# Turning the halves of h by transposing DMAs instead of TensorE, in the last stage of a fused layer

## The diff under test

For tiles 0 to 13 each half of h goes from `hhl` to `hT` by one transposing DMA that SyncE issues as soon as the half is written. Tiles 14 and 15 are turned by TensorE as before, but VectorE copies all their low halves. ScalarE now copies the turned x1 of tiles 2 and up. The writers of `hhl` wait until the transfer that read the buffer has landed. SyncE also issues the stores of the output, in the same queue.

```diff
+BY_DMA = NT - 2
...
+            def turn_h(t, a):
+
+                sp.wait_ge((hh_done, hl_done)[a], t + 1)
+                ge(sp, down, t - 1)
+                sp.dma_start_transpose(hT[t % 2][:, a], hhl[t % 2][:, a]).then_inc(hT_landed[a][t % 2], 16)
+
+            for t in range(-2, NT):
+                if t + 2 < BY_DMA:
+                    for a in range(2):
+                        turn_h(t + 2, a)
+                if t >= 0:
+                    sp.wait_ge(zo_done, t + 1)
+                    sp.dma_start(out[t * P:(t + 1) * P, :], zo[t % 2]).then_inc(out_stored[t % 2], 16)
...
-                if exists(t - 2, NT):
+                if exists(t - 2, NT) and t - 2 >= BY_DMA:
                     for a in range(2):
-                        ge(pe, hT_sb[a], t - 2)
+                        ge(pe, hT_sb[a], t - 2 - BY_DMA)
...
-                        pe.wait_ge(hT_sb[a], t - 1)
+                        if t - 2 < BY_DMA:
+                            pe.wait_ge(hT_landed[a][u], 16 * ((t - 2) // 2 + 1))
+                        else:
+                            pe.wait_ge(hT_sb[a], t - 1 - BY_DMA)
...
                 def copy_hT(a):
-                    if exists(t - 2, NT):
+                    if exists(t - 2, NT) and t - 2 >= BY_DMA:
...
-                    ge(act, hT_ready, 2 * (t - 2))
+                    if t - 3 >= 0:
+                        act.wait_ge(hT_landed[0][nu], 16 * ((t - 3) // 2 + 1))
                     act.activation(hhl[nu][:, 0], hid[nu], ACT.Copy, scale=inv[:, nu:nu + 1]).then_inc(hh_done, 1)
...
+                if exists(t + 1, NT) and t != 0:
+                    act.wait_ge(x1T_ready, t + 2)
+                    ge(act, up, t)
+                    act.activation(x1T[nu].rearrange("p a k t -> p (a k t)"), x1Tp, ACT.Copy).then_inc(x1T_sb, 1)
...
-                if exists(t + 1, NT) and not begun:
+                if exists(t + 1, NT) and t < 0:
                     copy_x1T(t + 1, nu)
-                if late(t) and exists(t - 2, NT):
+                if exists(t - 2, NT) and t - 2 >= BY_DMA:
...
                     dve.wait_ge(hh_done, t)
+                    if t - 3 >= 0:
+                        dve.wait_ge(hT_landed[1][nu], 16 * ((t - 3) // 2 + 1))
```

More of the change, by code:

```diff
@@ L235, in layer @@
         hT_sb = [sem("hT_high_sb"), sem("hT_low_sb")]
+        hT_landed = [[sem(f"hT_{name}_landed{u}") for u in range(2)] for name in ("high", "low")]
         down, z_done, stats2 = sem("down"), sem("z_done"), sem("stats2")
@@ L446, in _ @@
             spread_reciprocals(B * KT - 1, B * KT)
-            for t in range(NT):
-                sp.wait_ge(zo_done, t + 1)
-                sp.dma_start(out[t * P:(t + 1) * P, :], zo[t % 2]).then_inc(out_stored[t % 2], 16)
+            def turn_h(t, a):
[9 more added lines that the diff above has]
+                    sp.dma_start(out[t * P:(t + 1) * P, :], zo[t % 2]).then_inc(out_stored[t % 2], 16)
             for u in range(2):
@@ L730, in copy_hT @@
                 def copy_hT(a):
-                    if exists(t - 2, NT):
-                        act.wait_ge(hT_ready, 2 * (t - 2) + (a + 1))
+                    if exists(t - 2, NT) and t - 2 >= BY_DMA:
+                        act.wait_ge(hT_ready, 2 * (t - 2 - BY_DMA) + (a + 1))
                         ge(act, down, t - 3)
@@ L920, in one @@
                     dve.tensor_tensor(hid[u], silu, gu[:, F:2 * F], ALU.mult).then_inc(hid_done, 1)
-                if exists(t + 1, NT) and not begun:
+                if exists(t + 1, NT) and t < 0:
                     copy_x1T(t + 1, nu)
-                if late(t) and exists(t - 2, NT):
-                    dve.wait_ge(hT_ready, 2 * (t - 2) + 2)
+                if exists(t - 2, NT) and t - 2 >= BY_DMA:
+                    dve.wait_ge(hT_ready, 2 * (t - 2 - BY_DMA) + 2)
                     dve.wait_ge(down, t - 3)
```

## What the kernel has to compute

```python
x = layernorm(x + attention(x))                 # 2 x 1024 tokens, 256 wide, 16 heads with RoPE
gu = x @ ternary(w_gate_up).T                   # 256 -> 2048
gate, up = split(gu)
h = silu(gate) * up                             # 1024 wide
hn = h / sqrt(mean(h * h) + eps)
x = layernorm(x + hn @ ternary(w_proj).T)       # 1024 -> 256
```

## Baseline

| | before |
|---|---|
| median of 3 runs (lowest to highest) | 574.37 us (573.91 to 574.47) |
| the profiled execution, its time | 573.86 us |
| its span in the profile | 572.1 us |
| TensorE busy over the span | 544.4 us (95%) |
| VectorE busy | 478.0 us (84%) |
| ScalarE busy | 416.2 us (73%) |
| share of the 16 DMA engines that hardware queue 1 used | 24.3% |
| L598, transposes of h | 256, 16.9 us busy |
| L734, ScalarE copies of the turned h | 29, 28.2 us busy, 1020 ns each |
| L884, VectorE copies of the turned x1, 445 to 565 us | 14, 5.8 us busy, 418 ns each |
| DMA of 384 KB, SBUF to DRAM, issue to landing | 5.0 us |

### Its profile

How to read it: one execution, slowest core, us unless ns; L and a number is a source line. 1 busy time by engine, 2 the same in 40 slices (tenths; PEclk the granted TensorE clock), 3 DMA queues, 4 the chain that set the end, 5 groups by cost and what they waited for, 6 DMA issues and landing times.

```text
span 572.1 us, 9445 instructions
## 1 busy us (share of the span) xinstructions
PE 544.4 (95%) x3156; PEld 219.8 (38%) x3156; DVE 478.0 (84%) x873; ACT 416.2 (73%) x726; POOL 210.6 (37%) x406
## 2 busy tenths in 40 slices
PE   8975999999999999999999999999999899999994
PEld 3343522333323333333333333333233366666654
DVE  3997999898998988989989889898834488888865
ACT  6444646878878788788787887887787666666672
POOL 0666601254343432533334425310621133333322
PEclk9997999999999999999999999999999999999999
DMA  8969604202302212023021130304100010000001
GB/s 279 354 156 239 158 16 152 63 7 61 66 6 61 44 28 62 7 61 65 9 60 40 31 63 6 62 8 99 33 7 11 13 32 21 19 20 20 20 18 38
DMA packets 25648, 36.00 MB, mean 63 GB/s; under 512 B 5504, under 2 KB 19200, under 8 KB 25600
## 3 DMA queue, kind: packets, MB, share of 16 engines
q1 hardware_dynamic: 25600, 35.41, 24.3%
HBM read 24.45 MB, written 8.52 MB: 58 GB/s over the span
## 4 chain that ended last, share of the span: by engine, by line
PE 84%; DVE 9%; issue 3%; ACT 2%; DMA 1%; POOL 1%; POOLq 0%; DVEq 0%; ACTq 0%; SPq 0%
PE psum L522 22%; PE psum L508 21%; PE psum L493 19%; PE psum L581 8%; PE psum L610 5%; PE psum L569 2%; PE psum L479 2%; PE psum L598 2%; DVE mx L825 2%; DVE resid L805 2%; DVE probs L805 1%; DMA stage<-nmT 1%; PE psum L469 1%; PE psum L460 1%; ACT probs L734 1%
## 5 line engine op out<-in xcount | busy, mean ns | idle before, releaser
L825 DVE TENSOR_REDUCE mx<-psum 128x1 f32<-128x512 f32 x512 | 320.3, 683 | 36.3 <-PE psum L493 34.4
L758 ACT ACTIVATE probs<-psum 128x512 f32<-128x512 f32 x512 | 273.8, 596 | 74.9 <-PE psum L508 73.5
L493 PE MATMUL psum<-stage 96*128 96x512 bf16 x512 | 192.1, 382 | 7.3 <-DVE mx L825 3.6
L508 PE MATMUL psum<-stage 99*128 99x512 bf16 x512 | 192.4, 382 | 1.8 <-ACT probs L758 1.6
L522 PE MATMUL psum<-probs,vst 128*32 128x512 f32 x1024 | 140.5, 605 | 0.0
L508 PEld LDWEIGHTS psum<-stage 99*128 99x128 bf16 x512 | 49.4, 97 | 149.8 <-ACT probs L758 94.3
L493 PEld LDWEIGHTS psum<-stage 96*128 96x128 bf16 x512 | 49.6, 98 | 70.8 <-DVE mx L825 38.8
L581 PE MATMUL psum<-wT,stage 128*128 128x512 bf16 x256 | 58.2, 379 | 1.4 <-ACT osb L718 0.8
L1046 POOL TENSOR_TENSOR tq<-tsign 128x512 bf16<-128x512 bf16 x12 | 13.9, 1156 | 73.3 <-ACT tsign L768 73.3
L522 PEld LDWEIGHTS psum<-probs,vst 128*32 128x32 f32 x1024 | 20.7, 108 | 45.4 <-ACT probs L758 33.8
L1078 POOL TENSOR_SCALAR ve<-mv 128x1 f32<-128x1 f32 x16 | 6.4, 401 | 85.1 <-DVE mv L943 85.1
(11 more groups left out here) (88 smaller groups left out, 561.3 us busy)
## 6 DMA issues: line engine op xcount, KB each, us to landing
stage<-qk_parts SPq DMA_DIRECT2D x32, 192.0 KB, 3.6
stage<-qk_parts SPq DMA_DIRECT2D x32, 128.0 KB, 4.0
qk_parts<-part SPq DMA_DIRECT2D x8, 384.0 KB, 5.0
qk_parts<-wT SPq DMA_DIRECT2D x8, 384.0 KB, 4.7
early<-x_t SPq DMA_DIRECT2D x4, 512.0 KB, 8.2
attn<-w_gu SPq DMA_DIRECT2D x1, 2048.0 KB, 14.1
stage<-qk_parts SPq DMA_DIRECT2D x32, 64.0 KB, 4.0
resid<-x SPq DMA_DIRECT2D x2, 1024.0 KB, 7.0
```

The lines of the kernel that those rows point to most:

```text
L493: pe.matmul(scores[turn_of(m)], qst[0:KROWS, kk, h, t * P:(t + 1) * P], kst[0:KROWS, kk, h, half * CH:(half + 1) * CH], start=True, stop=T ...
L508: pe.matmul(scoresT[bank_of(i, m)], kst[0:KROWS + MROWS, kk, h, key * P:(key + 1) * P], qst[0:KROWS + MROWS, kk, h, c * CH:(c + 1) * CH], ...
L758: act.activation(probs[:, m % 8, :], scoresT[bank_of(i, m)], ACT.Exp, scale=SCALE).then_inc(exp_done, 1)
L825: dve.tensor_reduce(mx[:, h, c // 2, c % 2:c % 2 + 1], scores[turn_of(m)], AX_X, ALU.max).then_inc(sc_used, 1)
```

## A guess before measuring

TensorE set the pace at 7.24 us a tile; after the change VectorE would, at about 6.5 us. The gain, 0.74 us times 14 tiles, 10.4 us, less some tenths, gave 564.5 us, range 561 to 590 us.

## Timing with the edit

Run time went down by 0.95%.

| | before | changed |
|---|---|---|
| median | 574.14 us (572.25 to 574.47, 4 runs) | 568.07 us (567.78 to 568.88, 4 runs) |
| ratio to before, with 95% interval | | 0.9905 [0.9891, 0.9919] |
| the profiled execution, its time | 573.86 us | 567.78 us |
| its span | 572.1 us | 566.0 us |
| last stage, start of the gate and up matmuls of one tile to the next, mean of ten | 7.24 us | 6.64 us |

By the medians the change makes the kernel 6.07 us faster. The ratio, 0.9905, puts the gain at 0.95%, about 5.5 us.

The account below looks back on a forecast made before the run.

Parts of the forecast that it names:

- TensorE's slot of 0.89 us leaves: Last stage: without the 16 transposes of h, 0.89 us a tile, TensorE alone would need 6.35 us instead of 7.24 us.
- The transposing DMAs land in time: Transfers of h before the down projection: estimated 4.1 us for 256 KB, low half has 5.5 us, 1.4 us to spare.
- The way to a slower kernel: Transposing DMAs need 4 us or more of queue each, without overlap: 8 us a tile, about 585 us; chance of slower 0.38.
- The copy of the turned x1 is 0.35 us of VectorE's load: VectorE, between product for hid and low half of h: loses this copy, about 0.35 us, besides its 0.43 us wait.
- ScalarE gains a copy of about 0.4 us: ScalarE, per tile: loses two copies of about 1 us, gains one of about 0.4 us, stays far from the limit.
- VectorE takes over at 6.46 to 6.5 us a tile: Last stage: VectorE's 7.24 less 0.78 us becomes the limit, 6.46 us; gain 0.74 us times 14 tiles, 10.4 us.
- Some tenths go to the fill and the end: Around the steady tiles: some tenths of the 10.4 us gain go to the fill and first tile turned by TensorE again.

## Afterwards

### Why the prediction was right, and where it was off

The forecast was 564.5 us, 9.9 us faster, with 561 to 590 us as range. Measured were 568.07 us, 6.07 us faster. The direction holds and the size was too large.

The main cause of the gain: TensorE, which set the pace at 7.24 us a tile, no longer turns h (0.89 us a tile), and ScalarE, freed from 1.94 us of copies a tile, can copy the turned x1 in time. Both are needed. With the DMA transposes alone the kernel took 573.98 us, ratio to before 1.0017; with the copy on ScalarE alone 587.78 us, ratio 1.0243; with both 0.9905. Tiles took 7.10, 8.34 and 6.64 us in these three, and 7.24 us before. The tile did not fall to the 6.34 us that TensorE needs, since TensorE and VectorE hand work to each other both ways.

Point by point:

- **TensorE's slot of 0.89 us leaves, so that engine alone would need 6.35 us a tile.** Right: the fast tiles of the changed kernel take 6.34 us, and with part of VectorE's work left out nearly all of them do.
- **The transposing DMAs land in time: estimate 4.1 us for 256 KB, with 5.5 us to spare for the low half.** Right, and the estimate was high: they landed in a median of 3.1 us, and in the steady part none took more than 3.9 us. The way to a slower kernel, transfers that need 4 us or more of the queue each and set 8 us a tile, did not come: each held SyncE's queue for 1.24 us (median). With the transfers of tiles 2 to 13 left out a tile still took 6.64 us. Only the first turned tile held TensorE, by 1.04 us in the profile of the changed kernel; there the slowest transfer took 7.2 us to land. The Trainium skill, page "Advanced Engine Details and Errata", section on the X-bar transpose, says that transposing DMAs on this chip are as fast as plain ones; the trace agrees as far as it goes, with 3.1 us for 256 KB beside 3.7 us for plain loads of 192 KB and 4.9 us for plain stores of 384 KB; these plain ones have DRAM at one end and run in the attention part, and no run has a plain transfer of 256 KB inside SBUF.
- **The copy of the turned x1 is 0.35 us of VectorE's load.** This step had the wrong kind of cost. The copy stood behind the product for hid, which waits for the tile's last gate and up matmul, and TensorE's down projection waits for the copy. Put back on VectorE it cost 0.46 us a tile (7.10 against 6.64 us) and took the whole gain, while VectorE still waited 0.34 us a tile for TensorE. In the kernel before, the transposes of h covered this wait: taken away alone they could bring the tile from 7.24 to 7.10 us and no further. That the copy's place in VectorE's order is the reason is read from this trace; another place in that order was not tried.
- **ScalarE gains a copy of about 0.4 us and stays far from the limit.** The copy took 0.58 us, and the rest is right: ScalarE was busy for 38.9 of 70 us in the steady part.
- **VectorE takes over at 6.46 to 6.5 us a tile, 0.74 us gained times 14.** This is the term that was mis-sized. The larger of the two queues was taken, as if the other only waited. VectorE's own turn was even shorter than forecast, 6.34 us where it did not wait for TensorE, and 0.42 us of that is a wait for GpSimd. But TensorE (6.34 us) and VectorE hand work to each other both ways: the gate and up product one way, the low half of x1 the other. Once around this loop takes 13.20 us for two tiles. Tiles of 6.34 and 6.86 us alternate, 6.64 us in the mean of ten. With VectorE's operation on the low half of h cut to half its columns the tile fell to 6.38 us. So twelve tiles gave 0.61 us each, 7.34 us, where 0.74 us would have given 8.9 us.
- **Some tenths go to the fill and the end.** Too little. Of the 14 steps with a tile turned by DMA only twelve gained in full. The fill lost 0.36 us. The last of the 14 gained 0.32 us, since the down projection of tile 14 waits for ScalarE's copy of its turned high half, which stands in ScalarE's order behind the high half of tile 15. From the start of tile 15 to the end the changed kernel lost 1.88 us, and the clock accounts for 2.07 us lost there: in the profiled run TensorE idled for 2.56 us, the granted clock fell from 1.00 to 0.50 (1.2 instead of 2.4 GHz), and the down projection of tile 14 took 3.57 us instead of 1.91 us. With filler matmuls in that gap the clock stayed at 1.00 and the stretch was 2.06 us shorter. But the kernel with the copy of x1 put back on VectorE, and the one that leaves out the transfers of tiles 2 to 13, had the same gap and kept the clock, so a gap of this length is not always followed by the fall. In how many executions of the changed kernel the clock falls is not known. The Trainium skill, page "TensorE: Matmul & The Clock Gate", part 1, says that activity releases the throttle and its lack brings it back; the fall behind an idle time agrees, and the two profiles without a fall show that an idle time of 2.56 us need not bring it.

Of the difference between the two spans, 6.1 us, 0.87 us had arisen before the stage began. The time of the unchanged kernel varied by 2.2 us over its runs, so this part is not credited to the change, and the gain in the stage by these two profiles is 5.2 us. Why the first turned tile waits between 1.0 and 2.3 us for its DMA from one profile to the next was not tried. The traces show one candidate: SyncE issues a load of 512 KB at 454.74 us, 0.87 us ahead of the first transposing DMA and in the same queue, and one of the first transfers took 7.2 us to land, where the later ones took 3.0 to 3.9 us.

### What to carry to other kernels

When one engine is full, the work on it may hide a wait of its own: before taking 0.89 us off it, follow what its next piece of work waits for, because an in-order copy behind a long operation on another engine can take the place of what was removed. Here that left 0.14 of the 0.89 us a tile, until the copy moved. When two engines come out equally loaded and hand work to each other both ways, count the loop through both and whatever lies between (13.20 us for two tiles here, two GpSimd operations included), not the larger queue. A transposing DMA is a good home for a transpose that has a tile's time before its reader, and here SyncE's queue had the time to issue it.

### What the hardware showed that was not expected

- Twenty-eight transposing DMAs of 256 KB went through in about 1056 packets below 512 bytes each and landed in 3.1 us (median; 3.0 to 3.9 us in the steady part, up to 7.2 us for the first ones). With a DMA share of 0.55 against 0.07 the three engines' busy times in 70 us differed by less than 0.5 us.
- ScalarE takes 578 ns for the copy of 128 x 512 float16 out of PSUM, VectorE 418 ns. The slower engine was the better place.
- The same idle time of TensorE, 2.56 us in the drain, was followed by a granted clock of 0.50 in the changed kernel and of 1.00 in two other kernels. In the kernel with half of VectorE's work on the low half of h, 2.99 us of idle time were followed by 0.50.
